# A turn more between scores, spreading and sums in a graph layer's edge loop

## The chip, the cores and the metric

The kernel runs on one core of a Trainium2 chip. The metric is the device time of one execution in microseconds, lower is better; the median of three runs stands for the kernel.

## The reference

A layer norm and ReLU of x (3125 nodes, 64 features), then one attention step over 53,125 edges, and a GRU-like update added to x. Cut to what matters:

```python
edge_index = stack([src, dst]); h = maximum(layernorm(x), 0)
lin_x = h @ W_lin.T + b_lin
feat = concat([h[src], edge_attr, h[dst]], 1)             # 64 + 16 + 64
scores = relu(feat @ W_att1.T + b_att1) @ W_att2.T + b_att2
e = exp(scores - segment_max(scores, src)[src])
msg = segment_sum(e / segment_sum(e, src)[src] * lin_x[dst], src)
gi, gh = h @ W_ih.T + b_ih, msg @ W_hh.T + b_hh            # three gates each
new = (1 - z) * n + z * msg     # r, z: sigmoid of sums, n: tanh; h where a node has no edge
out = x + new
```

## The kernel before

**Scatter stage.** The nodes are split in 25 buckets of 125 (`HI`, `LO`): node n is lane n // 25 of bucket n % 25. Every edge is put into its source's bucket: DVE works out its place, and POOL scatters it to `sorted_rows` in DRAM with 416 indirect DMAs (L406). Each bucket fills whole tiles of 128 edges, 440 tiles in all. Beside this, PE makes two tables of node products (`src_table`, `dst_table`), and `map_tiles` (L895) works out for every tile its bucket (`owner`), its window of `src_table`, and what marks the first tile of a bucket (`apart`).

**Turns.** Then the tiles go through in 55 turns of 8 (`OCT`). The five engines each run their own list of turns, tied by semaphores; the order inside each list is written out by hand in a function `turn(v)`. For tiles of turn i:

- POOL gathers a row of `dst_table` per edge into `got` (L420), 8 indirect DMAs a turn, into one of `GOTS` = 5 buffers; buffer i is free when `scale_rows(i - GOTS)` is done.
- SP loads 8 windows of `src_table` (L377).
- DVE makes one-hot rows of each edge's lane (`make_onehots`, L944), PE turns them and the edge features (`turn_tiles`, L643 and L646), ACT copies them out of PSUM (`keep_turned`, L488 and L489), into `TURNED` = 3 buffers.
- PE makes the hidden layer in four products of two tiles (`hidden_of`, L662 and L665) with two PSUM banks; DVE adds the gathered part (`add_hidden`, L954) and reduces to a score (`score_tiles`, L961); `mask_scores` (L968) ends the turn's scores.
- Scores go back to lanes: split in three bf16 parts by ACT, DVE, ACT, DVE (L505, L973, L509, L978), turned by PE (`turn_scores`, L673), kept by ACT (L515), spread by PE (`spread_scores`, L681 and L685), reduced to the maximum of each lane in each tile by DVE (`find_tops`, L983), and made a running maximum (`find_runs`, L993), with a factor `fade` for what was summed before.
- The running maximum goes back to edges: split likewise (L521, L1007, L525, L1012), PE `shift_edges` (L693), DVE `shift_scores` (L1019, L1020), ACT's exponential (`power_of`, L537), DVE `scale_rows` (L1026), PE `sum_tiles` (L705, with the fp32 one-hot of `keep_onehot_f`, L498), DVE `accumulate` (L1041), and ACT `keep_accs` (L545) copies each tile's running sum into the slot of its bucket in `accs`. A later tile of the same bucket overwrites the slot; so the last one stays.

PSUM is tight. `spread_at` uses banks 5 and 6; `shift_at` lies in bank 5 and `score_T_at` in bank 6. So `turn_scores(i)` waits for `top_made` of i - 1 (L672), and `spread_scores(i)` for `power_from` of i - 1.

In PE's list, turn v holds: the first hidden product of v, the shift of v-2, scores of v-1 turned, the second product, the spread of v-1, the third product, the tiles of v+1 turned, the fourth product, the sums of v-2. In ACT's list the copies of v-4 stand ahead of `keep_turned(v+1)`. The eight addresses of `keep_accs` come as four numbers, each loaded into a register and divided (`pairs_of`, L316), and each copy waits for the copy before it (L544).

After the turns, `accs` is divided by its last column, the gates are made in five groups, and the result is stored.

Of the kernel before, what the change touches and what calls it, by code (L numbers as in the profile page):

```python
# [13 lines left out]
P = 128  # L14
# [25 lines left out]
GOTS = 5  # L40
TURNED = 3
FIRST_PIECE = 2 * OCT
# [8 lines left out]
PAIR_BASE = 32  # L51
MAGIC = 12582912.0
# [38 lines left out]
def gnn_kernel(nc, x, src, dst, rows, pack, out):  # L91
# [5 lines left out]
    with ctx:  # L97
# [27 lines left out]
        owner_pairs = sb("owner_pairs", [1, TILES // 2], I32)  # L125
        accs = sb("accs", [LO, PAIR_BASE, AUG])
# [31 lines left out]
        square = eb("square", [LO, HI, D])  # L158
# [7 lines left out]
        tab_dst = eb("tab_dst", [LO, HI, TAB])  # L166
        edge_w_rest = eb("edge_w_rest", [PAIR, PARTS, 2, H1])
# [10 lines left out]
        row_at = eb("row_at", [1, TILES])  # L178

# [17 lines left out]
        masked = [mb(f"masked{par}", [P, OCT]) for par in range(2)]  # L197
# [237 lines left out]
        def _(act):  # L435
# [65 lines left out]
            def score_high_of(i):  # L501
                act.wait_ge(masked_ready, i + 1)
                if i >= 1:
                    act.wait_ge(score_turned, i)
                s_.activation(score_parts[:, 0, :], masked[i % 2][:, :], ACT.Copy).then_inc(score_high, 1)  # L505
# [33 lines left out]
            def keep_accs(i):  # L539
                at = pairs_of(act, owner_pairs, i)  # L540
                for k in range(OCT):
                    act.wait_ge(acc_made, i * OCT + k + 1)
                    if i * OCT + k:
                        act.wait_ge(accs_kept, i * OCT + k)  # L544
                    s_.activation(accs[:, bass.ds(at[k], 1), :], acc[i % 2][:, k:k + 1, :], ACT.Copy  # L545
                                  ).then_inc(accs_kept, 1)

            def turn(v):
                if 0 <= v - 1 < TURNS:
                    score_high_of(v - 1)  # L550
                if 0 <= v - 2 < TURNS:
                    power_of(v - 2)
                if 0 <= v - 1 < TURNS:
                    score_mid_of(v - 1)
                    keep_score_T(v - 1)
                    keep_onehot_f(v - 1)
                if 0 <= v - 4 < TURNS:
                    keep_accs(v - 4)
# [3 lines left out]
                if 0 <= v - 1 < TURNS:  # L562
                    run_high_of(v - 1)
                    fade_of(v - 1)
                    run_mid_of(v - 1)
# [3 lines left out]
            for v in range(TURNS + 4):  # L569
                turn(v)  # L570
# [27 lines left out]
        def _(pe):  # L598
# [110 lines left out]
            def turn(v):  # L709
                now, last, before = v < TURNS, 0 <= v - 1 < TURNS, 0 <= v - 2 < TURNS  # L710
                if now:
                    hidden_of(v, 0)
                if before:
                    shift_edges(v - 2)
                if last:
                    turn_scores(v - 1)
                if now:
                    hidden_of(v, 1)
                if last:
                    spread_scores(v - 1, 0)  # L720
                    spread_scores(v - 1, 1)
                if now:
                    hidden_of(v, 2)
                if v + 1 < TURNS:
                    turn_tiles(v + 1)
                if now:
                    hidden_of(v, 3)
                if before:
                    sum_tiles(v - 2)

            turn_tiles(0)
            for v in range(TURNS + 2):
# [32 lines left out]
        def _(dve):  # L765
# [129 lines left out]
            def map_tiles():  # L895
# [12 lines left out]
                st.mark(v.scalar_tensor_tensor(out=owner_pairs[:, :], in0=owner[0:1, 1:TILES:2], scalar=float(PAIR_BASE),  # L908
                                               in1=owner[0:1, 0:TILES:2], op0=ALU.mult, op1=ALU.add))
# [55 lines left out]
            def mask_scores(i):  # L965
                tiles = slice(i * OCT, (i + 1) * OCT)
                st.sync()
                v.tensor_tensor(masked[i % 2][:, :], score[:, :], penalty[:, tiles], ALU.add  # L968
                                ).then_inc(masked_ready, 1)

            def split_scores(i):
                dve.wait_ge(score_high, i + 1)
                v.tensor_tensor(score_rest[:, :], masked[i % 2][:, :], score_parts[:, 0, :], ALU.subtract  # L973
# [244 lines left out]
```

## Time and profile before

| | |
|---|---|
| median of 3 runs | 1312.6 us (1312.19 to 1317.79) |
| the profiled execution | 1314.3 us |
| its span, first to last instruction | 1312.3 us |
| PE / weight loads busy | 632.0 / 517.5 us |
| DVE busy | 733.1 us |
| ACT busy | 392.9 us |
| POOL busy | 864.7 us |
| mean granted TensorE clock | 0.856 of full speed |

PE is TensorE's matmul, PEld its weight load, DVE VectorE, ACT ScalarE, POOL GpSimd, SP the engine that issues DMAs. "ACTq" is ACT's sequencer: what it does before an instruction reaches the engine. L12 is line 12 of the kernel. Busy shares over the whole span mix the scatter stage, the turns and the end; a change in the turns has to be read from single turns. An idle time in brackets is the engine's own wait before that instruction, with the one that ended it. A clock of 1.00 in a stretch is 2.4 GHz, 0.50 is 1.2 GHz.

### The profile page before, as it was taken

The numbers are of one execution on the slowest core, as the hardware profiler recorded it, in microseconds if no ns is written. First come the engines' busy times: TensorE is split into PE (matmuls) and PEld (weight loads), VectorE is DVE, ScalarE is ACT, GpSimd is POOL, SyncE is SP. The second block draws the span as 40 slices with busy tenths as digits, with TensorE's granted clock in tenths as the row PEclk, the third lists the DMA queues.
The fourth block names the chain that finished last, engine by engine and source line by source line (L and its number), as shares of the span: only waits on it lengthen the run. The fifth ranks groups of instructions, "written<-read, shape, count | busy, mean of one in ns | idle before, by whom it ended". The sixth has DMA issues, their size and how long they took to land.

```text
span 1312.3 us, 21373 instructions
## 1 busy us (share of the span) xinstructions
PE 632.0 (48%) x5391; PEld 517.5 (39%) x5391; DVE 733.1 (56%) x2912; ACT 392.9 (30%) x1383; POOL 864.7 (66%) x866
## 2 busy tenths in 40 slices
PE   0222122110000000017887888878787888888744
PEld 0100000000000000016776777767676777777633
DVE  8843232322222211015888878887888878878724
ACT  0211111110000000003445545444545445545431
POOL 0777777777777777767777776766676667664001
PEclk9999999999999999996787777877867778778655
DMA  8211010101000000038556555554555545556000
GB/s 284 93 44 32 21 39 15 43 15 38 11 11 11 11 10 11 11 120 285 162 164 162 153 144 152 157 158 132 152 151 158 144 136 163 151 153 124 14 0 24
DMA packets 105072, 126.54 MB, mean 96 GB/s; under 512 B 21159, under 2 KB 88584, under 8 KB 103542
## 3 DMA queue, kind: packets, MB, share of 16 engines
q1 hardware_dynamic: 70230, 69.82, 17.7%
q0 software_dynamic: 34432, 52.44, 16.2%
q10 hardware_dynamic: 288, 2.93, 0.6%
q8 instruction: 44, 0.72, 0.2%
q14 instruction: 78, 0.64, 0.2%
HBM read 107.55 MB, written 17.55 MB: 95 GB/s over the span
## 4 chain that ended last, share of the span: by engine, by line
POOL 32%; PE 28%; issue 16%; DVE 13%; ACT 7%; ACTq 2%; DMA 2%; SPq 0%; DVEq 0%; POOLq 0%
POOL sorted_rows L406 32%; PE psum L662 6%; PE psum L665 6%; PE psum L705 5%; PE psum L685 3%; ACT accs L545 3%; PE psum L681 2%; PE psum L643 2%; DVE weighed L961 2%; DVE acc L1041 2%; DVE hidden L954 2%; PE psum L752 2%; DVE onehot L944 1%; ACT onehot_T L488 1%; ACT feat_T L489 1%
## 5 line engine op out<-in xcount | busy, mean ns | idle before, releaser
L420 POOL DMA_INDIRECT got<-dst_table,entries x440 | 442.7, 1006 | 188.2 <-issue 134.2
L406 POOL DMA_INDIRECT sorted_rows<-pay,addr x416 | 416.0, 1000 | 156.6 <-issue 126.5
L662 PE MATMUL psum<-window,onehot_T 125*128 125x144 bf16 x1320 | 192.4, 266 | 22.2 <-DMA window<-src_table 10.8
L643 PE MATMUL psum<-ident_b,onehot 128*126 128x128 bf16 x440 | 60.7, 285 | 286.0 <-DVE onehot L944 286.0
L665 PE MATMUL psum<-edge_w,feat_T 100*128 100x144 bf16 x1320 | 193.6, 267 | 0.0
L643 PEld LDWEIGHTS psum<-ident_b,onehot 128*126 128x126 bf16 x440 | 52.7, 200 | 287.8 <-DVE onehot L944 287.8
L545 ACT ACTIVATE accs<-acc 125x65 f32 x440 | 113.5, 258 | 154.4 <-DVE acc L1041 77.7
L824 DVE TENSOR_TENSOR edge_rest<-edges,pay 128x256 f32<-128x256 f32 x26 | 11.0, 424 | 252.6 <-ACT pay L446 252.6
L954 DVE TENSOR_TENSOR hidden<-psum,got 128x288 f32<-128x288 f32 x220 | 99.7, 453 | 88.4 <-PE psum L665 69.4
L631 PE MATMUL psum<-wp,hcT 65*128 65x480 f32 x50 | 48.5, 1072 | 180.4 <-ACT hcT L459 180.4
L662 PEld LDWEIGHTS psum<-window,onehot_T 125*128 125x128 bf16 x1320 | 118.2, 117 | 35.3 <-issue 13.0
L665 PEld LDWEIGHTS psum<-edge_w,feat_T 100*128 100x128 bf16 x1320 | 128.5, 119 | 0.0
L1041 DVE SCALAR_TENSOR_TENSOR acc<-acc,fade,psum 125x65 f32<-125x65 f32 x440 | 120.6, 274 | 5.4 <-ACT accs L545 3.1
L705 PE MATMUL psum<-scaled,onehot_f 128*125 128x65 f32 x880 | 118.8, 294 | 2.4 <-DVE scaled L1026 2.4
L961 DVE SCALAR_TENSOR_TENSOR weighed<-hidden,wp 128x144 bf16<-128x144 f32 x440 | 117.4, 303 | 0.2
L705 PEld LDWEIGHTS psum<-scaled,onehot_f 128*125 128x125 f32 x880 | 115.5, 212 | 2.5 <-issue 2.4
L446 ACT ACTIVATE pay<-edges 128x256 bf16<-128x256 f32 x26 | 10.8, 414 | 339.8 <-DMA sorted_rows<-pay,addr 339.8
L631 PEld LDWEIGHTS psum<-wp,hcT 65*128 65x128 f32 x50 | 12.6, 312 | 204.8 <-issue 204.8
L488 ACT ACTIVATE onehot_T<-psum 126x512 bf16<-126x512 bf16 x110 | 65.3, 594 | 90.1 <-PE psum L646 88.7
L983 DVE TENSOR_REDUCE tops<-psum 125x4 f32<-125x512 f32 x110 | 74.9, 681 | 0.2 <-PE psum L685 0.2
L944 DVE TENSOR_TENSOR onehot<-iota_b,local_b 128x1000 bf16<-128x1000 bf16 x55 | 65.7, 1194 | 0.0
L685 PE MATMUL psum<-score_T,sel 24*125 24x128 bf16 x440 | 65.2, 288 | 0.0
(166 smaller groups left out, 973.5 us busy)
## 6 DMA issues: line engine op xcount, KB each, us to landing
window<-src_table SPq DMA_DIRECT2D x440, 108.0 KB
got<-dst_table,entries POOLq DMA_INDIRECT x440
sorted_rows<-pay,addr POOLq DMA_INDIRECT x416, 2.1
entries<-sorted_rows SPq DMA_DIRECT2D x4, 1378.0 KB, 10.6
sorted_rows<-pad_rows SPq DMA_DIRECT2D x2, 1430.0 KB, 12.1
sorted_rows<-pad_rows ACTq DMA_DIRECT2D x2, 1430.0 KB, 12.4
src_table<-tab_split SPq DMA_DIRECT2D x5, 540.0 KB
dst_table<-tab_dst SPq DMA_DIRECT2D x5, 507.8 KB
```

The lines of the kernel that those rows point to most:

```text
L406: g.indirect_dma_start(sorted_rows, bass.IndirectOffsetOnAxis(ap=addr[0:lanes, c * SPAN + k:c * SPAN + k + 1], axis=0), pay[s][0:lanes, k, ...
L420: g.indirect_dma_start(got[s][:, k, :], None, dst_table, bass.IndirectOffsetOnAxis(ap=entries[:, i * OCT + k, C_DST:C_DST + 1].bitcast(U32 ...
L545: s_.activation(accs[:, bass.ds(at[k], 1), :], acc[i % 2][:, k:k + 1, :], ACT.Copy).then_inc(accs_kept, 1)
L643: t.transpose(onehot_ps[q][:, k % QUAD, :], onehot[i % TURNED][:, k, :], ident_b[:, :])
L662: t.matmul(o, onehot_T[i % TURNED][0:LO, k, :], window[par][0:LO, k, part * H1:(part + 1) * H1], start=(part == 0), stop=False)
L665: ins = t.matmul(o, feat_T[par][:, d, :], edge_w[:, part, e, :], start=False, stop=(part == PARTS - 1))
L685: ins = t.matmul(spread_at[q][:, k % QUAD, :], sel[:, k, :], score_T[:, :], start=False, stop=True, skip_group_check=True)
L705: ins = t.matmul(sum_at[q][:, k % QUAD, :], onehot_f[par][:, k, :], scaled[par][:, k, :], start=True, stop=True)
L944: v.tensor_tensor(onehot[i % TURNED][:, :, 0:LO], iota_b[:, 0:LO].unsqueeze(1).broadcast_to((P, OCT, LO)), local_b[:, tiles].unsqueeze(2). ...
L954: v.tensor_tensor(hidden[d][:, :, :], hidden_ps[d % 2], got[s][:, 2 * d:2 * d + 2, 0:H1], ALU.add).then_inc(hidden_read, 1)
L961: st.mark(v.scalar_tensor_tensor(out=weighed[:, k, :], in0=hidden[d][:, e, :], scalar=0.0, in1=const("w2"), op0=ALU.max, op1=ALU.mult, acc ...
L1041: v.scalar_tensor_tensor(out=acc[par][:, k, :], in0=before, scalar=fade[i % FADES][:, k:k + 1], in1=sum_at[k // QUAD][:, k % QUAD, :], op0 ...
```

## The change

`shift_edges`, `power_of`, `scale_rows` and `sum_tiles` run three turns behind the hidden products where it was two, `spread_scores` and everything up to the running maximum two where it was one, `accumulate` four and `keep_accs` five. `turn_scores` stays one turn behind but moves, on PE, from after the first hidden product to after the fourth; on ACT its copy out moves to the end of the turn. `turn_tiles` moves up, behind the second product, and its copies on ACT move ahead of `keep_accs`. One-hots are made two turns ahead. Buffers grow: `GOTS` 6, `TURNED` 5, four `masked`; the first piece of entries holds 24 tiles, was 16. `keep_accs` loads eight slot numbers, one for each tile, and its copies don't wait for one another: a tile's running sum goes to the bucket's slot only if it is the bucket's last tile, otherwise to one of eight spare slots (26 to 33), so that no two copies of a turn write the same place. `map_tiles` makes these numbers. `square` shares memory with `tab_dst`. The diff without unchanged lines, save in the lists of turns:

```diff
@@ -37,9 +37,10 @@
-GOTS = 5
-TURNED = 3
-FIRST_PIECE = 2 * OCT
+GOTS = 6
+TURNED = 5
+MASKS = 4
+FIRST_PIECE = 3 * OCT
@@ -49,6 +50,7 @@
+SLOTS = HI + 1 + OCT
@@ -122,8 +124,8 @@
-        owner_pairs = sb("owner_pairs", [1, TILES // 2], I32)
-        accs = sb("accs", [LO, PAIR_BASE, AUG])
+        slot_of = sb("slot_of", [1, TILES], I32)
+        accs = sb("accs", [LO, SLOTS, AUG])
@@ -164,6 +165,7 @@
+        square = tab_dst[:, :, 0:D]
@@ -176,6 +178,8 @@
+        is_end = eb("is_end", [1, TILES])
+        aside = eb("aside", [1, TILES])
@@ -194,7 +198,7 @@
-        masked = [mb(f"masked{par}", [P, OCT]) for par in range(2)]
+        masked = [mb(f"masked{s}", [P, OCT]) for s in range(MASKS)]
@@ -537,36 +541,40 @@
     s_.activation(scaled[i % 2][:, :, D], power[:, :], ACT.Exp).then_inc(power_ready, 1)
 
 def keep_accs(i):
-    at = pairs_of(act, owner_pairs, i)
+    at = [act.value_load(slot_of[0:1, i * OCT + k:i * OCT + k + 1], min_val=0, max_val=SLOTS - 1)
+          for k in range(OCT)]
+    if i >= 1:
+        act.wait_ge(accs_kept, i)
+    act.wait_ge(acc_made, (i + 1) * OCT)
     for k in range(OCT):
-        act.wait_ge(acc_made, i * OCT + k + 1)
-        if i * OCT + k:
-            act.wait_ge(accs_kept, i * OCT + k)
-        s_.activation(accs[:, bass.ds(at[k], 1), :], acc[i % 2][:, k:k + 1, :], ACT.Copy
-                      ).then_inc(accs_kept, 1)
+        ins = s_.activation(accs[:, bass.ds(at[k], 1), :], acc[i % 2][:, k:k + 1, :], ACT.Copy)
+    ins.then_inc(accs_kept, 1)
 
 def turn(v):
-    if 0 <= v - 1 < TURNS:
+    last, before, third = 0 <= v - 1 < TURNS, 0 <= v - 2 < TURNS, 0 <= v - 3 < TURNS
+    if last:
         score_high_of(v - 1)
-    if 0 <= v - 2 < TURNS:
-        power_of(v - 2)
-    if 0 <= v - 1 < TURNS:
+    if third:
+        power_of(v - 3)
+    if last:
         score_mid_of(v - 1)
-        keep_score_T(v - 1)
-        keep_onehot_f(v - 1)
-    if 0 <= v - 4 < TURNS:
-        keep_accs(v - 4)
+    if before:
+        keep_onehot_f(v - 2)
     if v + 1 < TURNS:
         keep_turned(v + 1, 0)
         keep_turned(v + 1, 1)
-    if 0 <= v - 1 < TURNS:
-        run_high_of(v - 1)
-        fade_of(v - 1)
-        run_mid_of(v - 1)
+    if 0 <= v - 5 < TURNS:
+        keep_accs(v - 5)
+    if before:
+        run_high_of(v - 2)
+        fade_of(v - 2)
+        run_mid_of(v - 2)
+    if last:
+        keep_score_T(v - 1)
 
 keep_turned(0, 0)
 keep_turned(0, 1)
-for v in range(TURNS + 4):
+for v in range(TURNS + 5):
     turn(v)
 
 def keep_norm_T(u):
@@ -707,29 +715,29 @@
         ins.then_inc(summed, 1)
 
 def turn(v):
-    now, last, before = v < TURNS, 0 <= v - 1 < TURNS, 0 <= v - 2 < TURNS
+    now, last = v < TURNS, 0 <= v - 1 < TURNS
+    before, third = 0 <= v - 2 < TURNS, 0 <= v - 3 < TURNS
     if now:
         hidden_of(v, 0)
+    if third:
+        shift_edges(v - 3)
+    if now:
+        hidden_of(v, 1)
+    if v + 1 < TURNS:
+        turn_tiles(v + 1)
     if before:
-        shift_edges(v - 2)
+        spread_scores(v - 2, 0)
+        spread_scores(v - 2, 1)
+    if now:
+        hidden_of(v, 2)
+        hidden_of(v, 3)
     if last:
         turn_scores(v - 1)
-    if now:
-        hidden_of(v, 1)
-    if last:
-        spread_scores(v - 1, 0)
-        spread_scores(v - 1, 1)
-    if now:
-        hidden_of(v, 2)
-    if v + 1 < TURNS:
-        turn_tiles(v + 1)
-    if now:
-        hidden_of(v, 3)
-    if before:
-        sum_tiles(v - 2)
+    if third:
+        sum_tiles(v - 3)
 
 turn_tiles(0)
-for v in range(TURNS + 2):
+for v in range(TURNS + 3):
     turn(v)
 
 def turn_norm(u):
@@ -905,8 +913,14 @@
-    st.mark(v.scalar_tensor_tensor(out=owner_pairs[:, :], in0=owner[0:1, 1:TILES:2], scalar=float(PAIR_BASE),
-                                   in1=owner[0:1, 0:TILES:2], op0=ALU.mult, op1=ALU.add))
+    for k in range(OCT):
+        st.mark(v.memset(aside[:, k:TILES:OCT], HI + 1.0 + k))
+    st.mark(v.memset(is_end[:, TILES - 1:TILES], 1.0))
+    st.link(v.tensor_tensor(is_end[:, 0:TILES - 1], owner[0:1, 1:TILES], owner[0:1, 0:TILES - 1],
+                            ALU.not_equal))
+    st.link(v.tensor_tensor(row_at[:, :], owner[0:1, :], aside[:, :], ALU.subtract))
+    st.link(v.tensor_tensor(row_at[:, :], row_at[:, :], is_end[:, :], ALU.mult))
+    st.link(v.tensor_tensor(slot_of[:, :], row_at[:, :], aside[:, :], ALU.add))
@@ -965,12 +979,12 @@
-    v.tensor_tensor(masked[i % 2][:, :], score[:, :], penalty[:, tiles], ALU.add
+    v.tensor_tensor(masked[i % MASKS][:, :], score[:, :], penalty[:, tiles], ALU.add
...
-    v.tensor_tensor(score_rest[:, :], masked[i % 2][:, :], score_parts[:, 0, :], ALU.subtract
+    v.tensor_tensor(score_rest[:, :], masked[i % MASKS][:, :], score_parts[:, 0, :], ALU.subtract
...
@@ -1031,7 +1045,7 @@
-        dve.wait_ge(accs_kept, (i - 1) * OCT)
+        dve.wait_ge(accs_kept, i - 1)
@@ -1044,67 +1058,69 @@
         yield
 
 def turn(v):
-    now, last, before = v < TURNS, 0 <= v - 1 < TURNS, 0 <= v - 2 < TURNS
-    accs_of = accumulate(v - 3) if 0 <= v - 3 < TURNS else iter(())
+    now, last = v < TURNS, 0 <= v - 1 < TURNS
+    before, third = 0 <= v - 2 < TURNS, 0 <= v - 3 < TURNS
+    accs_of = accumulate(v - 4) if 0 <= v - 4 < TURNS else iter(())
     if now:
         if last:
             dve.wait_ge(masked_ready, v)
         add_hidden(v, 0)
     if last:
         split_scores(v - 1)
-    if before:
-        shift_scores(v - 2)
+    if third:
+        shift_scores(v - 3)
     next(accs_of, None)
+    if now:
+        score_tiles(v, 0)
     if last:
         split_scores_last(v - 1)
-    if now:
-        score_tiles(v, 0)
-    next(accs_of, None)
-    if v + 1 < TURNS:
-        make_onehots(v + 1)
     next(accs_of, None)
     if now:
         add_hidden(v, 1)
     next(accs_of, None)
-    if before:
-        scale_rows(v - 2)
+    if v + 2 < TURNS:
+        make_onehots(v + 2)
+    next(accs_of, None)
+    if third:
+        scale_rows(v - 3)
     next(accs_of, None)
     if now:
         score_tiles(v, 1)
     next(accs_of, None)
-    if last:
-        find_tops(v - 1, 0)
+    if before:
+        find_tops(v - 2, 0)
     next(accs_of, None)
     if now:
         add_hidden(v, 2)
     next(accs_of, None)
-    if last:
-        find_tops(v - 1, 1)
-        find_runs(v - 1)
+    if before:
+        find_tops(v - 2, 1)
+        find_runs(v - 2)
     if now:
         score_tiles(v, 2)
-    if last:
-        find_fade(v - 1)
-        split_run(v - 1)
+    if before:
+        find_fade(v - 2)
+        split_run(v - 2)
     if now:
         add_hidden(v, 3)
-    if last:
-        split_run_last(v - 1)
+        score_tiles(v, 3)
+    if before:
+        split_run_last(v - 2)
     if now:
-        score_tiles(v, 3)
         mask_scores(v)
     for _ in accs_of:
         pass
 
 take_entries(0)
 make_onehots(0)
-for i in range(TURNS + 3):
+make_onehots(1)
+for i in range(TURNS + 4):
     turn(i)
     for n in range(1, 1 + PIECES):
         if i == max(0, tiles_in[n].start // OCT - AHEAD):
             take_entries(n)
 
-dve.wait_ge(accs_kept, TILES)
+dve.wait_ge(accs_kept, TURNS)
 den_v = accs[:, 0:HI, D]
 v.tensor_scalar(none_f[:, :], den_v, 0.5, None, ALU.is_lt).then_inc(none_f_ready, 1)
 st.link(v.tensor_scalar(den[:, :], den_v, 0.5, None, ALU.max))
```

## Rows read from the trace of the kernel before

**Rows 1.** The page's slices (40 equal parts): granted TensorE clock, tenths of full speed.
```profile
PEclk9999999999999999996787777877867778778655
```

**Rows 2.** Mask L968: all 55 instructions, then the second by the timeline (start, us).
```profile
L968 DVE TENSOR_TENSOR masked<-score,penalty x55: 166/166/200, 594.9 to 1231.9; 128x8 f32<-128x8 f32 x55
...
611.52 0.17 DVE L968 TENSOR_TENSOR masked<-score,penalty 128x8 f32<-128x8 f32 x1
```

**Rows 3.** Groups of 640 to 1240 us: busy, mean ns | idle before, releaser.
```profile
L420 POOL DMA_INDIRECT got<-dst_table,entries x392 | 395.2, 1008 | 169.0 <-issue 115.4 <-DVE scaled L1026 53.6
```

**Rows 4.** Waits of 640 to 1240 us: total us, times, longest.
```profile
PE psum L673 <- DVE score_parts L978: 79.7, 51, 2.0
...
ACT accs L545 <- DVE acc L1041: 71.7, 95, 1.4
...
ACT accs L545 <- ACT accs L545: 69.1, 315, 0.5
```

**Rows 5.** Windows: stretch, length, busy of PE, PEld, DVE, ACT, POOL, clock, DMA.
```profile
940.47:951.20 10.73, 7.76 (x98) 6.67 (x95) 9.43 (x44) 5.60 (x21) 6.09 (x7) 1.00 0.57 156
...
951.20:964.18 12.98, 11.56 (x95) 10.28 (x95) 9.69 (x44) 6.20 (x22) 9.36 (x10) 0.61 0.49 134
```

**Rows 6.** Timeline of PE, a turn at full clock: start, length, idle before.
```profile
941.89 0.23 PE L673 MATMUL psum<-ident_b,score_parts 128*24 128x128 bf16 x1 [1.37 <-DVE score_parts L978]
...
942.05 0.36 PE L662 MATMUL psum<-window,onehot_T 125*128 125x144 bf16 x3
...
942.82 0.38 PE L681 MATMUL psum<-onehot_T,outside_b 126*125 126x512 bf16 x1
...
944.23 0.36 PE L662 MATMUL psum<-window,onehot_T 125*128 125x144 bf16 x3
...
946.44 1.90 PE L705 MATMUL psum<-scaled,onehot_f 128*125 128x65 f32 x16
...
949.05 0.35 PE L662 MATMUL psum<-window,onehot_T 125*128 125x144 bf16 x3 [0.71 <-issue]
...
950.53 0.35 PE L693 MATMUL psum<-run_parts,onehot_T 125*128 125x3 bf16 x8 [0.57 <-DVE run_parts L1012]
```

**Rows 7.** Timeline of PE, the next turn, at the low level.
```profile
952.62 0.28 PE L673 MATMUL psum<-ident_b,score_parts 128*24 128x128 bf16 x1 [1.73 <-DVE score_parts L978]
...
952.83 0.54 PE L662 MATMUL psum<-window,onehot_T 125*128 125x144 bf16 x3
...
954.24 0.63 PE L681 MATMUL psum<-onehot_T,outside_b 126*125 126x512 bf16 x1
...
958.07 0.63 PE L643 MATMUL psum<-ident_b,onehot 128*126 128x128 bf16 x4
...
960.79 2.50 PE L705 MATMUL psum<-scaled,onehot_f 128*125 128x65 f32 x16
...
963.12 0.35 PE L662 MATMUL psum<-window,onehot_T 125*128 125x144 bf16 x3
```

**Rows 8.** Timeline of DVE: first add_hidden of a turn; the copy behind its tops.
```profile
940.47 0.46 DVE L954 TENSOR_TENSOR hidden<-psum,got 128x288 f32<-128x288 f32 x1 [1.72 <-PE psum L665]
...
947.79 0.15 DVE L992 COPY runs<-runs 125x1 f32<-125x1 f32 x1
```

**Rows 9.** ACT's queue: register loads (L316) and address work (L545), ns min/median/max.
```profile
L316 ACTq TENSOR_LOAD <-owner_pairs x220: 271/276/470, 636.2 to 1255.6; - x110
...
L316 ACTq FUSED_REGOPS  x220: 147/150/175, 636.7 to 1256.0; - x110
...
L545 ACTq FUSED_REGOPS  x440: 82/86/93, 638.6 to 1259.6; - x147
```

**Rows 10.** Timeline of ACT in the drain: copies that start and end a set.
```profile
1250.70 0.26 ACT L545 ACTIVATE accs<-acc 125x65 f32 x1 [2.09 <-DVE acc L1041]
...
1256.38 0.26 ACT L545 ACTIVATE accs<-acc 125x65 f32 x1 [2.08 <-issue]
...
1259.70 0.26 ACT L545 ACTIVATE accs<-acc 125x65 f32 x1 [0.22 <-ACT accs L545]
```

More of the change, by code:

```diff
@@ L157, in gnn_kernel @@
         edge_rest = eb("edge_rest", [P, SPAN, ED])
-        square = eb("square", [LO, HI, D])
         mean = eb("mean", [LO, HI])
@@ L504, in score_high_of @@
                     act.wait_ge(score_turned, i)
-                s_.activation(score_parts[:, 0, :], masked[i % 2][:, :], ACT.Copy).then_inc(score_high, 1)
+                s_.activation(score_parts[:, 0, :], masked[i % MASKS][:, :], ACT.Copy).then_inc(score_high, 1)
             def score_mid_of(i):
@@ L1019, in shift_scores @@
                 st.link(v.tensor_reduce(shift[:, :], shift_at, AX.X, ALU.add))
-                v.tensor_tensor(power[:, :], masked[i % 2][:, :], shift[:, :], ALU.subtract
+                v.tensor_tensor(power[:, :], masked[i % MASKS][:, :], shift[:, :], ALU.subtract
                                 ).then_inc(power_from, 1)
```

## The prediction

> **What bounds the kernel now.** I read the page's slices first, then the waits of the long middle stage, then single turns. The slices show two stages: a scatter stage in which only POOL is busy, up to about 575 us, then the turns, in which PE and DVE stand at 7 to 8 tenths and the granted TensorE clock flickers between its two levels [rows 1]. The change touches the turns. The mask, issued once a turn, is the pace marker: 55 of them, the second at 611.52 us and the last at 1231.9, so 53 steps of (1231.9 - 611.5) / 53 = 11.71 us [rows 2]. The step before the second is longer, since the first gathers are still arriving; I leave it alone.
>
> No engine is full for 11.71 us. POOL issues 8 gathers a turn: busy 395.2 and issue time 115.4 for 392 of them gives 1.303 us each, 10.4 us a turn; it also waits 53.6 us for `scaled` [rows 3]. DVE is busy 9.4 of 10.73 us [rows 5]. PE's one large wait is `turn_scores` on `score_parts`: 79.7 us in 51 turns, 1.56 us each, and behind it in PE's queue stand three of the turn's four hidden products [rows 4]. ACT loses 71.7 + 69.1 us around the copies of running sums, 2.8 us a turn [rows 4].
>
> Two turns show what ends each. The one at full clock (1.00, 2.4 GHz) takes 10.73 us, the one at mean 0.61 takes 12.98, PE busy 11.56 of it [rows 5]. In the first, PE idles 1.37 us before `turn_scores` and, at its end, 0.71 us before the next turn's first hidden product, waiting for ACT's `keep_turned`, which is queued behind the copies. So the full-clock turn is set by ACT and the slow one by PE. Work per turn on PE at full clock, from starts: a hidden product 942.82 - 942.05 = 0.77, scores turned 0.16, both spreads 1.41, tiles turned (946.44 - 944.23) - 2 x 0.77 = 0.67, sums 1.90, shift 0.35 [rows 6]. Total 4 x 0.77 + 0.16 + 1.41 + 0.67 + 1.90 + 0.35 = 7.6. At the low level (1.2 GHz): hidden 1.41, spreads (958.07 - 954.24) - 1.41 = 2.42, tiles 2.72 - 1.41 = 1.31, sums 2.5, and about 0.9 for scores and shift (an estimate, twice their full-clock sum less a little): 12.8 [rows 7].
>
> **The change, part by part.** *Later spread, shift and sums.* PE no longer waits early in the turn for a chain DVE - ACT - DVE of the same turn; the 1.56 us go. Next is what comes late instead. `turn_scores(v-1)` now stands after the fourth hidden product, and it still waits for both halves of `tops` of turn v-2, which DVE now makes in turn v, after its third `add_hidden`. Behind that wait on PE are the sums and the next turn's first hidden product, for which DVE waits. That is a loop. DVE's part: from a turn's first `add_hidden` to the end of the second `tops` is 947.79 - 940.47 = 7.32 us for the same set of instructions, of which about 0.17 was a wait for `score_mid` that the new order covers: 7.15 [rows 8]. PE's part at full clock: 0.16 + 1.90 + 0.77, and 0.1 + 0.15 for the hand-overs (an estimate from gaps between neighbouring rows). Loop 7.15 + 2.83 + 0.25 = 10.2 us. At the low level PE's part is 0.2 + 2.5 + 1.41 = 4.1: loop 11.5. A turn wholly at the low level would be PE's own 12.8, with no idle in it.
>
> *One-hots two turns ahead.* Same 55 instructions, moved; the extra one before turn 0 (1.2 us) lies in the time in which DVE waits for the first gathers. Six `got` buffers against one turn more of life: the gather's distance in turns from its use is as before, so POOL's floor stays 10.4. Cost 0.
>
> *Copies of running sums.* Before: 4 register loads a turn, each 0.276 us with 0.150 of register work and an assertion behind it, which with the gaps is 0.53 each, 2.1 us [rows 9]; then 8 copies at the spacing of 0.48 that the wait for the copy before forces ((1259.70 - 1256.38) / 7 = 0.474); a whole set is 5.68 us in the drain, from 1250.70 to 1256.38 [rows 10]. After: 8 loads, not divided into two numbers. If the 0.150 of register work was the division alone, a load costs 0.276 + 0.018 + gaps, 0.36, in all 2.9 us; if it stays, 8 x 0.53 = 4.3. Copies without the wait: lower bound 0.16 (a 0.26 us copy overlaps its neighbour by 0.1), upper 0.26 + 0.09 of register work; I take 0.2, the sequencer's 0.09 and its gaps, 1.6 us. I take 0.36 for the load, since nothing is left to divide. A set is then 4.5 us against 5.7, and it has moved behind `keep_turned`, so PE never waits for it. ACT's chain within a full-clock turn, from the first `add_hidden`: power and score parts done at 1.2, one-hots to 2.4, `keep_turned` to 3.9 (its sequencer is 0.8 ahead), loads from 3.1 to 6.0, copies to 7.6, `run_high` done at 7.9. DVE asks for `run_high` at 7.15 + 0.2 + 0.46 + 0.38 = 8.2. Covered, with 0.3 to spare. With loads at 0.53, `run_high` comes at 9.3 and a turn is 8.2 + 1.1 + 1.35 for the fourth `add_hidden`, its scores and the mask = 10.7; where the tiles are turned at the low clock (1.3 + 1.41 us later) 11.4 to 11.6.
>
> The Trainium skill, page "Runtime: NRT & Kernel Launch", section "Instruction fetch mechanics", gives about 200 ns for a register load; the 276 ns of rows 9 is higher and comes from this engine and tile, so the row decides. By the page's figure eight loads would be 0.6 us shorter and nothing in the sum would move, because this chain is covered.
>
> *Small things.* The added DVE steps in `map_tiles` lie in the scatter stage, which POOL alone sets; 0. Window loads keep their wait and have over a turn of slack; 0. The drain has one turn more of ACT work: five sets of copies after the last mask in place of four. Before, 4 sets and the work between them took 1231.9 to 1259.96, 28.1 us [rows 2, 10]; after, 5 x 4.5 and about 6.5 of the rest, 29: +1 us. With slow loads 5 x 5.9: +8 us.
>
> **The clock.** Full clock fell after PE had idled 0.71 + 0.57 + 1.73 us in a few us, and rose again after unbroken work; 1.37 us alone didn't lower it [rows 6, 7]. In the new full-clock turn PE is done with its fourth hidden product at about 4.6 us (0.77 + 0.67 + 1.41 + 2 x 0.77 and 0.2) and then idles until 7.2: one gap of 2.6 us. I expect it to lower the clock about as often as now. Then sums and first hidden product run slow (11.5 us), after which the slow work eats the gap of the next turn, which ends at 10.2 to 11 at risen clock. A pair 11.5 + 10.2 is 10.85 a turn; some pairs stay slow longer. **I take 10.9 us.**
>
> **Sum.** Against the profiled execution, 1314.3 us (span 1312.3 and 2.0 around it): 53 x (11.71 - 10.9) = 42.9 off, drain +1: 1272.4. The median of the runs is 1312.6, 1.7 under it: **1271 us**.
>
> **Rivals.**
> (A) The forecast, 10.6 to 11.3 a turn: 1255 to 1292. Chance 0.50.
> (B) The gap doesn't lower the clock. Then the loop is 10.2, and POOL's 10.4 is the bound: 1314.3 - 53 x 1.31 + 1 - 1.7 = 1244. For it: PE's busy share at full clock rises only a little (7.6 of 10.4), against it that the gap is longer than any now. 0.12.
> (C) ACT's loads keep 0.53 us and become the bound, 11.4 a turn: 1314.3 - 53 x 0.31 + 8 - 1.7 = 1304. For it: the register work could be the address and the assertion, not the division. 0.14, nearly all of it faster.
> (D) The other side: the `tops` wait on PE, 2.6 us in one piece, takes the clock down in most turns, and the sums, the first hidden product and all before the next gap run at the low level. A wholly low turn is 12.8, a good one 10.4; break-even with 11.71 is (11.71 - 10.4) / 2.4 = 55% low turns. At 75%: 12.2 a turn, 1314.3 + 26 + 1 - 1.7 = 1340. Against it: a low turn has no idle in it, and unbroken work raised the clock within about 10 us. 0.13.
> The Trainium skill, page "TensorE: Matmul & The Clock Gate", part 1, says that the slow level is the default and activity releases it; by that rule 75% low turns with PE never idle can't last. The trace agrees as far as the slow turn of rows 7 goes, whose clock rose at its end.
> (E) The change moves the wait and wins nothing: `tops` for `score_parts`, mean turn 11.65 to 11.8. 1309 to 1318. 0.11.
>
> **How the numbers follow.** About 0.5% (6.5 us) is what a measurement of this kernel can tell from no change. Faster: A, B and 0.13 of C, 0.75. Same: E and the rest of C, 0.12. Slower: D, 0.13. The range takes B's time, A and C, with some us of E's edge: 1242 to 1308.
>
> **What would show it.** In the waits of the new turns: `turn_scores` waits for `tops`, once a turn, about 2.5 us at full clock and near 0 at the low; the wait on `score_parts` is gone, ACT's self-waits too. Load spacing on ACT's queue 0.36; copies 0.2. Masks 10.9 apart, in two kinds, 10.2 to 10.5 and about 11.5. No 12.9 us turns. DVE waits for its first hidden product, hardly for `run_high`. Wrong, if DVE's waits name ACT (C), if the mean clock of the turns is above 0.9 (B) or below 0.7 (D), or if gathers keep DVE waiting, which would mean that POOL's floor has risen above 10.4.

## The result, and the profile after

The changed kernel takes 1309.07 us, the kernel before 1314.35 in the same runs: a ratio of 0.9944 (95% interval 0.9928 to 0.996). It is faster, by 0.6% where 3% were forecast, and its time lies above the range (1242 to 1308) by 1 us. The profiled execution has a span of 1307.8 us against 1312.3.

The clock of the slices, and the mask's 55 instructions with the second of them (as [rows 1] and [rows 2]; the mask is L982 now):

```profile
PEclk9999999999999999997878777788778877787655
...
L982 DVE TENSOR_TENSOR masked<-score,penalty x55: 159/167/241, 594.6 to 1217.7; 128x8 f32<-128x8 f32 x55
...
608.15 0.17 DVE L982 TENSOR_TENSOR masked<-score,penalty 128x8 f32<-128x8 f32 x1
```

The 53 steps from the second mask to the last take (1217.7 - 608.15) / 53 = 11.50 us; they took 11.70 in [rows 2]. So the span can be laid out in four parts. The second mask is 3.4 us earlier (611.52 to 608.15), the 53 steps bring 10.8, the stretch from the last mask to `none_f` goes from 28.1 to 34.5 us and takes 6.4 back, and what follows `none_f` goes from 52.3 to 55.6 and takes 3.3 back. 3.4 + 10.8 - 6.4 - 3.3 = 4.5, as between the spans.

The waits of 640 to 1240 us (total us, times, longest), the lines that answer [rows 3, 4]:

```profile
ACT accs L550 <- DVE acc L1055: 136.3, 45, 3.5
POOL got L424 <- issue: 112.4, 352, 1.3
...
PE psum L681 <- DVE tops L997: 99.5, 51, 3.2
DVE hidden L968 <- PE psum L673: 89.8, 40, 3.3
POOL got L424 <- DVE scaled L1040: 42.2, 42, 2.8
```

PE's wait of 79.7 us for `score_parts` is gone, and a wait of 99.5 us for `tops` stands in its place, once a turn. DVE waits for a hidden product 89.8 us (62.0 before). POOL still waits for `scaled` once in nearly every turn, so it doesn't set the pace. ACT's wait ahead of the copies is its register loads, named by the view for the semaphore beside them; ACT has that time, as will be seen.

One pair of turns, as [rows 5] (stretch, length, busy of PE, PEld, DVE, ACT, POOL, clock, DMA):

```profile
1049.38:1059.63 10.25, 8.97 (x98) 7.80 (x95) 9.32 (x43) 4.91 (x21) 6.44 (x7) 0.84 0.42 115
1059.63:1072.35 12.72, 9.95 (x104) 9.07 (x101) 9.30 (x44) 5.12 (x22) 9.96 (x10) 0.76 0.75 203
```

And PE in the second of them, the timeline's columns being start, length and idle before:

```profile
1063.83 0.35 PE L673 MATMUL psum<-edge_w,feat_T 100*128 100x144 bf16 x3
1066.95 0.27 PE L681 MATMUL psum<-ident_b,score_parts 128*24 128x128 bf16 x1 [2.77 <-DVE tops L997]
1067.15 3.62 PE L713 MATMUL psum<-scaled,onehot_f 128*125 128x65 f32 x16
1070.56 0.57 PE L670 MATMUL psum<-window,onehot_T 125*128 125x144 bf16 x3
1070.92 0.57 PE L673 MATMUL psum<-edge_w,feat_T 100*128 100x144 bf16 x3
```

This is the loop of the prediction. PE is done with the fourth hidden product at 1064.18, idles 2.77 us, and comes out of the gap at the low level. The sums take 1070.56 - 1067.15 = 3.41 us until the next product starts, and DVE, whose mask was issued at 1068.92, gets the first hidden product only at 1072.35:

```profile
1068.92 0.17 DVE L982 TENSOR_TENSOR masked<-score,penalty 128x8 f32<-128x8 f32 x1
1072.35 0.46 DVE L968 TENSOR_TENSOR hidden<-psum,got 128x288 f32<-128x288 f32 x1 [3.26 <-PE psum L673]
```

In the 10.25 us turn before, the clock had risen, the gap is shorter and the sums are quick:

```profile
1056.63 0.22 PE L681 MATMUL psum<-ident_b,score_parts 128*24 128x128 bf16 x1 [1.28 <-DVE tops L997]
1056.78 1.96 PE L713 MATMUL psum<-scaled,onehot_f 128*125 128x65 f32 x16
```

The loop closes in every turn, but the turns don't come in two kinds. From one first `add_hidden` to the next, the 50 turns from 629.89 to 1209.50 us take 10.14 to 12.75 us, 11.59 in the mean. In 18 of them the sums run at full clock (1.77 to 1.85 us to the start of the next product), in 18 all or nearly all of them at the low level (3.11 to 3.42), and in the 14 others the level changes within them (2.11 to 2.95). The next product starts at the low level in 34 of the 50.

### The profile page after: what moved, and what is told of

Its sections match the earlier page's. It is cut to its first block, busy times and chain, and to the rows that moved or that the text cites. A ratio compares the mean times of both kernels' runs of the same rounds, so it can differ in the third digit from the quotient of the medians.

```text
span 1307.8 us, 21659 instructions
## 1 busy us (share of the span) xinstructions
PE 621.3 (48%) x5391; PEld 518.5 (40%) x5391; DVE 724.1 (55%) x2926; ACT 344.6 (26%) x1383; POOL 865.2 (66%) x866
## 4 chain that ended last, share of the span: by engine, by line
POOL 31%; DVE 23%; PE 19%; issue 18%; ACT 3%; ACTq 2%; DMA 2%; SPq 0%; DVEq 0%; POOLq 0%
POOL sorted_rows L410 31%; PE psum L713 10%; DVE acc L1055 7%; DVE onehot L958 4%; DVE weighed L975 3%; DVE tops L997 3%; PE psum L673 3%; PE psum L670 3%; ACTq L544 2%; PE psum L760 2%; DVE hidden L968 1%; DVE own L796 1%; ACT onehot_f L502 1%; DMA window<-src_table 1%; PE psum L681 1%
## 5 line engine op out<-in xcount | busy, mean ns | idle before, releaser
L670 PE MATMUL psum<-window,onehot_T 125*128 125x144 bf16 x1320 | 185.7, 259 | 19.3 <-DMA window<-src_table 12.3
L651 PE MATMUL psum<-ident_b,onehot 128*126 128x128 bf16 x440 | 53.5, 262 | 286.7 <-DVE onehot L958 286.7
L673 PE MATMUL psum<-edge_w,feat_T 100*128 100x144 bf16 x1320 | 186.6, 259 | 0.0
L968 DVE TENSOR_TENSOR hidden<-psum,got 128x288 f32<-128x288 f32 x220 | 99.1, 451 | 115.0 <-PE psum L673 96.1
L651 PEld LDWEIGHTS psum<-ident_b,onehot 128*126 128x126 bf16 x440 | 46.9, 180 | 288.2 <-DVE onehot L958 288.2
L713 PE MATMUL psum<-scaled,onehot_f 128*125 128x65 f32 x880 | 153.7, 348 | 2.4 <-DVE scaled L1040 2.4
L713 PEld LDWEIGHTS psum<-scaled,onehot_f 128*125 128x125 f32 x880 | 144.3, 258 | 7.7 <-issue 2.4
L670 PEld LDWEIGHTS psum<-window,onehot_T 125*128 125x128 bf16 x1320 | 118.4, 116 | 24.0 <-DMA window<-src_table 12.9
L673 PEld LDWEIGHTS psum<-edge_w,feat_T 100*128 100x128 bf16 x1320 | 123.1, 115 | 0.0
L550 ACT ACTIVATE accs<-acc 125x65 f32 x440 | 71.2, 244 | 173.6 <-DVE acc L1055 136.3
L450 ACT ACTIVATE pay<-edges 128x256 bf16<-128x256 f32 x26 | 10.8, 414 | 336.3 <-DMA sorted_rows<-pay,addr 336.3
L681 PE MATMUL psum<-ident_b,score_parts 128*24 128x128 bf16 x55 | 12.5, 227 | 103.7 <-DVE tops L997 103.7
## 6 DMA issues: line engine op xcount, KB each, us to landing
entries<-sorted_rows SPq DMA_DIRECT2D x4, 1352.0 KB, 12.4
```

The source lines that it names most:

```text
L550: ins = s_.activation(accs[:, bass.ds(at[k], 1), :], acc[i % 2][:, k:k + 1, :], ACT.Copy)
L651: t.transpose(onehot_ps[q][:, k % QUAD, :], onehot[i % TURNED][:, k, :], ident_b[:, :])
L670: t.matmul(o, onehot_T[i % TURNED][0:LO, k, :], window[par][0:LO, k, part * H1:(part + 1) * H1], start=(part == 0), stop=False)
L673: ins = t.matmul(o, feat_T[par][:, d, :], edge_w[:, part, e, :], start=False, stop=(part == PARTS - 1))
L713: ins = t.matmul(sum_at[q][:, k % QUAD, :], onehot_f[par][:, k, :], scaled[par][:, k, :], start=True, stop=True)
L968: v.tensor_tensor(hidden[d][:, :, :], hidden_ps[d % 2], got[s][:, 2 * d:2 * d + 2, 0:H1], ALU.add).then_inc(hidden_read, 1)
```

## The experiments

Three theories stood against each other first. **L**: the wait for `tops` stands in PE's queue ahead of the sums and the next turn's first hidden product, so DVE's part of a turn and PE's sums add up instead of overlapping, and the gap lowers the clock exactly for these sums. **R1**: ACT's eight register loads set the turn. **R2**: PE's own work at the low clock does, in whatever order. The table gives, for all kernels, the median, the ratio to the kernel before in the same runs with its interval, the mean distance of masks ((last - first) / 54) and the stretch from the last mask to the span's end.

| kernel | us | ratio | per turn | after last mask |
|---|---|---|---|---|
| before | | 1 | 11.80 | 80.4 |
| changed | 1309.1 | 0.9944 (0.9928 to 0.996) | 11.54 | 90.1 |
| e1_sums_first | 1258.0 | 0.9546 (0.9508 to 0.9583) | 10.59 | 87.8 |
| e2_tops_early | 1256.2 | 0.9531 (0.9491 to 0.957) | 10.57 | 89.7 |
| e3_pairs | 1301.4 | 0.9872 (0.9829 to 0.9915) | 11.53 | 84.0 |
| e4_warm | 1257.1 | 0.9531 (0.9481 to 0.9581) | 10.60 | 90.6 |
| e5_first_pairs | 1253.4 | 0.9513 (0.949 to 0.9537) | 10.67 | 80.8 |
| e6_half_gathers | 1209.8 | 0.9178 (0.9148 to 0.9208) | 9.93 | 78.7 |
| e7_half_sums | 1269.2 | 0.9631 (0.9601 to 0.9662) | 10.87 | 87.7 |
| e8_copies_alone | 1302.1 | 0.9907 (0.9871 to 0.9944) | 11.53 | 78.9 |
| e9_order_alone | 1310.0 | 0.9951 (0.9932 to 0.9969) | 11.47 | 91.0 |
| e10_all_three | 1247.6 | 0.9474 (0.9459 to 0.9489) | 10.55 | 80.7 |
| e11_five_bufs | 1244.5 | 0.9436 (0.9397 to 0.9475) | 10.59 | 77.4 |

**Sums ahead of the turned scores.** One swap in PE's list of the changed kernel.

```diff
+    if third:
+        sum_tiles(v - 3)
     if last:
         turn_scores(v - 1)
-    if third:
-        sum_tiles(v - 3)
```

> The changed kernel with one swap in PE's list: the sums of v-3 ahead of the turned scores of v-1. Theory L (the wait for tops stands in PE's queue ahead of the sums and the next first hidden product, so that DVE's 7.15 us and PE's 1.96 to 3.4 us of sums add up in one loop): the sums now run in the gap, the loop loses them, turns go from 11.5 to 10.4 to 10.9 us, total 1250 to 1275 us. Rival R1 (ACT's eight register loads, 0.53 us each, set the turn): nothing changes, 1303 to 1311. Rival R2 (PE's own work at the low clock sets it, in whatever order): within 10 us of the changed kernel.

1258.0 us: 51 us off by two lines, at the place that theory L names. R1 and R2, which leave the turn as it was, are out: ACT's loads and PE's work are the same. Its waits from 640 to 1190 us:

```profile
POOL got L424 <- issue: 120.1, 394, 0.3
...
DVE hidden L968 <- DMA got<-dst_table,entries: 27.0, 23, 3.2
```

POOL no longer waits for `scaled`; DVE waits for gathered rows, which it did nowhere in the turns of the changed kernel. The turns now go at POOL's pace: from 640 to 1140 us it is busy 383.89 us with 381 gathers and spends the other 116.1 us issuing them, 10.5 us for eight.

```profile
640.00:1140.00 500.00, 429.75 (x4527) 373.92 (x4525) 446.23 (x2047) 238.96 (x995) 383.89 (x381) 0.85 0.62 167
```

**Both tops early on DVE.** PE's list as changed; on DVE the second `tops` stands right behind the first.

```diff
-    if now:
-        score_tiles(v, 1)
-    next(accs_of, None)
     if before:
         find_tops(v - 2, 0)
     next(accs_of, None)
+    if before:
+        find_tops(v - 2, 1)
+    next(accs_of, None)
     if now:
+        score_tiles(v, 1)
+    next(accs_of, None)
+    if now:
         add_hidden(v, 2)
-    next(accs_of, None)
     if before:
-        find_tops(v - 2, 1)
         find_runs(v - 2)
```

> The changed kernel with the second tops on DVE moved ahead of score_tiles 1 and add_hidden 2; PE's and ACT's lists untouched. Theory L: the loop is shorter by what it was moved past, 0.46 + 0.37 + 2 x 0.19 = 1.2 us; low turns 12.7 -> 11.5, full-clock turns stay at POOL's 10.3 to 10.4, mean 10.8 to 11.1, total 1275 to 1290. R1: 1303 to 1311. R2: within 10 us of the changed kernel.

1256.2 us, 19 us under the range expected, so the theory's size was too small. DVE's part is 5.9 us where it was 7.1, as expected, and three of the four turns whose sums run wholly at the low level take 11.4 to 11.7 us, near the 11.5 expected; but there are only these four. The shorter gap is the likely reason; no run separates it from the shorter loop. The mean clock of 640 to 1140 us is 0.86, where the changed kernel has 0.79. The windows, the changed kernel first, then this one:

```profile
640.00:1140.00 500.00, 414.21 (x4094) 373.10 (x4094) 401.51 (x1852) 214.94 (x903) 360.36 (x358) 0.79 0.56 154
```

```profile
640.00:1140.00 500.00, 424.25 (x4559) 374.27 (x4559) 442.04 (x2066) 237.93 (x1000) 383.96 (x381) 0.86 0.62 168
```

**A gap filled.** 24 products without use in front of the turned scores, and ahead of them a wait until DVE has read the sums that lie in the same PSUM bank.

```diff
+    if now and v >= 4:
+        pe.wait_ge(acc_made, (v - 4) * OCT + QUAD)
+        for _ in range(24):
+            t.matmul(banks[2][:, 384:512], ident_b[:, :], ident_b[:, :], start=True, stop=True)
     if last:
         turn_scores(v - 1)
```

> The changed kernel with 24 extra 128 x 128 bf16 products (into unused PSUM columns, 1.3 us at full clock) ahead of the turned scores, in the gap in which PE waits for tops; the result isn't used. Theory L with the gap of 2.8 us as what lowers the clock: the gap falls to 1.4 us, the clock of the turns rises from 0.79 to over 0.9, 12.7 us turns go, mean 10.4 to 10.8, total 1255 to 1280. If the clock falls for another reason, the extra work costs 1 to 2.6 us in low turns and the total is 1310 to 1360.

More work, and 52 us less time than the changed kernel: 1257.1. From 986 to 1069 us the clock stays at 1.00 for eight turns of 10.29 us, and it stood at 1.00 from 648 to 864 us too. It isn't cured: from 864 to 972 us the mean is 0.89, with turns of up to 13.0 us, although no gap there is over 1.72 us. What lowers it there, no run tells. The windows of this kernel, and the gap in one turn:

```profile
986.42:1068.75 82.33, 70.24 (x956) 63.67 (x954) 74.53 (x346) 40.14 (x168) 62.83 (x65) 1.00 0.63 171
640.00:1140.00 500.00, 435.97 (x5686) 395.67 (x5684) 444.74 (x2051) 238.31 (x996) 382.63 (x386) 0.96 0.62 169
```

```profile
1052.44 1.50 PE L737 MATMUL psum<-ident_b 128*128 128x128 bf16 x24
1055.46 0.22 PE L681 MATMUL psum<-ident_b,score_parts 128*24 128x128 bf16 x1 [1.52 <-DVE tops L1001]
1055.60 1.96 PE L713 MATMUL psum<-scaled,onehot_f 128*125 128x65 f32 x16
```

The order that puts the sums behind `tops` is still there, and costs next to nothing once the clock holds: the loop is 10.3 then, no longer than the 10.5 of POOL. So the order makes the gap and puts the sums behind it, and the fall of the clock in the gap makes it expensive. It takes both.

**Half of the sums.** After the first two turns only every second tile is summed: the kernel leaves out half of the sums, and its output isn't the layer's.

```diff
-    for k in range(q * QUAD, (q + 1) * QUAD):
+    for k in range(q * QUAD, (q + 1) * QUAD, 1 if i < 2 else 2):
```

> The changed kernel with half of the sums' products left out after the first two turns (four of eight tiles a turn are not summed). It measures the term that the sums have in the loop: 16 passes take 1.96 us at full clock and 3.4 at the low, so low turns lose 1.7 us, 12.7 -> 11.0, full-clock turns stay at 10.3, mean 10.5 to 10.9, total 1250 to 1278. With the low sums at 2.5 us, as was predicted, they would lose 1.25. R1 (ACT's loads set the turn): 1303 to 1311.

1269.2 us, within what was expected: taking half of the sums off the changed kernel takes 40 us off. It shows that the sums are in the loop. The total doesn't tell their size at the low level: with every second turn at the low level a mean turn loses 0.85 us by the 3.4 and 0.62 by the 2.5, and it lost 0.67; and POOL, busy or issuing for all of 640 to 1140 us here, cuts the gain off. The rows tell it. Between products at the low level (0.57), the half takes 718.89 - 717.15 = 1.74 us, so the whole takes 3.48:

```profile
716.33 0.57 PE L673 MATMUL psum<-edge_w,feat_T 100*128 100x144 bf16 x3
716.96 0.26 PE L681 MATMUL psum<-ident_b,score_parts 128*24 128x128 bf16 x1
717.15 1.94 PE L713 MATMUL psum<-scaled,onehot_f 128*125 128x65 f32 x8
718.89 0.56 PE L670 MATMUL psum<-window,onehot_T 125*128 125x144 bf16 x3
```

**Four pair loads for eight single ones.** `map_tiles` packs the slot numbers in pairs (not shown).

```diff
-    at = [act.value_load(slot_of[0:1, i * OCT + k:i * OCT + k + 1], min_val=0, max_val=SLOTS - 1)
-          for k in range(OCT)]
+    at = []
+    for k in range(QUAD):
+        two = act.value_load(slot_pairs[0:1, i * QUAD + k:i * QUAD + k + 1], min_val=0, max_val=34 * 34 - 1)
+        at += [two % 34, two // 34]
```

> The changed kernel with the eight slot numbers loaded as four pairs and divided, as before the change; copies and spare slots untouched. A load costs 0.53 us either way, so 2.1 us less ACT work a turn. Theory L: turns stay at 11.5, the drain alone gets shorter, 3 to 5 sets of 2.1 us: 1299 to 1303. R1: the turns get shorter as well, by 0.5 to 1 us each: 1255 to 1280.

1301.4 us, as expected. The turns don't move (11.53 against 11.54), what follows the last mask is 6 us shorter. So the loads aren't what sets the turns, and they are what lengthens the drain. On ACT's queue of the changed kernel (ns, min/median/max) a load is followed by the same 147 ns of register work although nothing is divided, as [rows 9]; the copies' own is down from 86 to 46, and at 86 again with pairs, so the division sits there:

```profile
L544 ACTq TENSOR_LOAD <-slot_of x440: 271/275/472, 645.5 to 1250.1; - x147
L544 ACTq FUSED_REGOPS  x440: 147/147/169, 646.0 to 1250.4; - x147
...
L550 ACTq FUSED_REGOPS  x440: 46/46/57, 650.0 to 1251.7; - x147
```

The last sets of copies, in the changed kernel and with pairs, show the period at which the drain runs: 5.17 us and 3.38 us a set (5.68 in [rows 10]).

```profile
1240.40 1.29 ACT L550 ACTIVATE accs<-acc 125x65 f32 x8 [4.21 <-issue]
1245.57 1.28 ACT L550 ACTIVATE accs<-acc 125x65 f32 x8 [3.89 <-issue]
1250.74 1.42 ACT L550 ACTIVATE accs<-acc 125x65 f32 x8 [3.89 <-issue]
```

```profile
1241.68 1.29 ACT L554 ACTIVATE accs<-acc 125x65 f32 x8 [2.08 <-DVE acc L1061]
1245.06 1.29 ACT L554 ACTIVATE accs<-acc 125x65 f32 x8 [2.08 <-issue]
```

**The two parts of the change, each alone.** The copies' part on the old orders (spare slots, eight loads, eight copies without waits between; the diff is against the kernel before), and the new orders with the old `keep_accs` (the same lines the other way round on the changed kernel):

```diff
-    at = pairs_of(act, owner_pairs, i)
-    for k in range(OCT):
-        act.wait_ge(acc_made, i * OCT + k + 1)
-        if i * OCT + k:
-            act.wait_ge(accs_kept, i * OCT + k)
-        s_.activation(accs[:, bass.ds(at[k], 1), :], acc[i % 2][:, k:k + 1, :], ACT.Copy
-                      ).then_inc(accs_kept, 1)
+    at = [act.value_load(slot_of[0:1, i * OCT + k:i * OCT + k + 1], min_val=0, max_val=SLOTS - 1)
+          for k in range(OCT)]
+    if i >= 1:
+        act.wait_ge(accs_kept, i)
+    act.wait_ge(acc_made, (i + 1) * OCT)
+    for k in range(OCT):
+        ins = s_.activation(accs[:, bass.ds(at[k], 1), :], acc[i % 2][:, k:k + 1, :], ACT.Copy)
+    ins.then_inc(accs_kept, 1)
```

> The kernel before with the copies' part alone: spare slots, eight loads, eight copies without waits between; all lists of turns as before. A set is 8 x 0.53 + 8 x 0.11 = 5.1 us against 2.1 + 3.8 = 5.9, and keep_turned stands behind it: full-clock turns get 0.5 to 0.8 us shorter, turns at the low clock don't, the drain 4 x 0.6: 1290 to 1303 on the time of before of 1314. If loads cost more than the waits they replace: 1314 to 1330.

> The changed kernel with the copies' part undone: four pair loads and eight copies that wait for one another; one turn more and all orders as changed. Theory L: ACT has the time for it in the turns (it idles over 2 us each), which stay at 11.5; the drain's five sets are 5.9 in place of 5.1 us, so 0 to 4 us over the changed kernel: 1305 to 1315, that is: the order alone wins next to nothing over the kernel before, since the wait for tops takes what the wait for score_parts gave. If the order were what brought the gain and the copies only harmless, it would be at 1300 or less.

The copies alone give 0.9907, the order alone 0.9951, both together 0.9944, the first two within what was expected. The gains don't add. In the old order the copies bring 0.27 us a turn (11.80 to 11.53). In the new one the loop through `tops` sets the turns, and the copies aren't in it: 11.47 with the old copies, 11.54 with the new. The order's drain is 11 us longer (91.0 against 80.4 after the last mask), which is more than half of what its turns bring. The intervals of the three overlap in part; that copies alone are better than both isn't shown beyond doubt.

**What bounds after the repair.** First the swap and the pairs in one kernel, then that kernel with half of the gathers left out after the sixth turn (DVE's waits count them accordingly, and the output isn't the layer's):

> Both edits that helped: sums ahead of the turned scores on PE, and the eight slot numbers loaded as four pairs. Theory L: the turns are already at POOL's pace (10.5 us), so the pairs add only the drain's gain, as they did alone (about 8 us): 1247 to 1253 us. If the loads had a part in the turns: below 1243.

1253.4 us, 0.4 us over what was expected. The stretch after the last mask lost 7 us, as expected; the turns came out 0.08 us longer each, which gives 4 of them back. POOL is busy or issuing throughout here too; its gathers took 1.015 us each where they took 1.008 with the swap alone, which is 0.06 us a turn. What made them slower, no run tells.

```diff
-    for k in range(OCT):
+    for k in range(0, OCT, 1 if i < GOTS else 2):
         g.indirect_dma_start(
```

> The kernel of both edits, but after the first six turns only the even four of a turn's eight tiles are gathered (the odd ones keep what lies in the buffer, so part of the gathering is left out). If POOL's issue pace (8 x 1.30 us) is what now bounds the turns: they fall to DVE's own 9.5 us or the clock's limit, total 1195 to 1225. If PE or DVE already bound them: within 8 us of the kernel of both edits.

1209.8 us, and masks 9.93 us apart: POOL's gathers were the bound of the repaired kernel (10.67 us a turn), and the next bound is 0.7 us below. DVE is the nearest to full there, 431.18 us busy in 460; that it is the bound wasn't tested:

```profile
640.00:1100.00 460.00, 412.67 (x4413) 360.41 (x4412) 431.18 (x1998) 236.82 (x979) 190.21 (x194) 0.85 0.51 137
```

**All three edits, and five buffers.** Sums first, tops early and pairs:

> Sums ahead of the turned scores, both tops early on DVE, and pairs. POOL's pace of 10.4 to 10.5 us a turn already bounds the turns with one of the two, so the second adds little: 1243 to 1254 us, turns 10.4 to 10.5. A clear gain over the kernel with two edits (below 1240) would mean that POOL isn't the bound.

1247.6 us, with the turns at 10.55 as with one edit: POOL's pace. The last kernel also takes the sixth `got` buffer back:

```diff
-GOTS = 6
+GOTS = 5
```

> The kernel of all three edits with five buffers for the gathered rows in place of six. Every kernel with the changed order ends 3.3 us later after its last result than the two with the old order, in POOL's last step. If the sixth buffer (and its two semaphores) is behind that, the stretch from none_f to the end goes from 55.6 to 52.3 us and the total from 1248 to 1244 or 1245, provided that five are enough: POOL then waits for scaled one turn earlier, which has over a turn of slack. If it is the order, it stays at 55.6. If five are too few, the turns get longer: over 1252.

1244.5 us, the best here, 5.6% under the kernel before (0.9397 to 0.9475). Five buffers are enough, as POOL never waits for one for longer than the 0.3 us between its gathers. And the 3.3 us at the end follow the buffers, not the order: e8_copies_alone, old order and five buffers, has 4.25 us as well, and e9_order_alone, with six, has 7.52. POOL's last step, which all engines wait for, with six and with five:

```profile
L99 POOLq DRAIN  x1: 7517/7517/7517, 1238.7 to 1238.7; - x1
```

```profile
L99 POOLq DRAIN  x1: 4248/4248/4248, 1238.3 to 1238.3; - x1
```

Six buffers with half of the gathers left out (e6_half_gathers) take 5.88, where the same kernel with all of them takes 7.52, so the number of gathers counts too. Why one buffer and its two semaphores more make the step longer, no run here tells.

## Why the prediction was wrong

**The mechanism was right.** The wait for `tops` took the place of the wait for `score_parts`; it is 2.77 us after a stretch at full clock, where 2.6 was worked out; the turn whose sums run at full clock is 10.25 us, where 10.2 stood; the clock falls in the gap; and a slow start of a turn eats part of its gap (1.28 and 0.88 us). Neither the copies (C) nor POOL (B) became the bound. D's slow sums did come, wholly or nearly so in 18 of 50 turns, but not its 75% of low turns. E, almost no gain, was nearest in time (1309 to 1318); C's 11.4 a turn is nearer to the 11.50 measured than E's 11.65, but the pairs rule its mechanism out. The time missed the range by only 1 us because the range reached to E's edge, which is no merit of the forecast.

**The step that failed is the price of the slow half of the pair, its sums first: 3.41 us, not 2.5.** The 2.5 was the row at 960.79 in [rows 7], and that row ends at 963.29, while the next row, at 963.12, already shows hidden products at the full-clock length of 0.35. The clock had risen inside it. The trace of before has sums wholly at the low level, in its last turns, 1232.99 - 1229.64 = 3.35 us to the start of the next product, and the prediction didn't look there:

```profile
1229.28 0.57 PE L665 MATMUL psum<-edge_w,feat_T 100*128 100x144 bf16 x3
1229.64 3.56 PE L705 MATMUL psum<-scaled,onehot_f 128*125 128x65 f32 x16
1232.99 0.40 PE L693 MATMUL psum<-run_parts,onehot_T 125*128 125x3 bf16 x8
```

A bound from the other rows was at hand as well: hidden products go from 0.77 to 1.41 (x 1.83), and 1.90 x 1.83 is 3.5. The same 2.5 stands in the 12.8 us of a wholly low turn; with 3.4 that is 13.7.

With 3.4 the low loop is 7.15 + 0.25 + 0.2 + 3.4 + 1.41 = 12.4 us, and 12.7 was measured; the other 0.3 is mainly the first hidden product, which takes 1.78 us to DVE's start at the low level, not 1.41 + 0.15. The forecast also had the low level in every second turn. The means show what each part did:

| part of the loop, us | forecast, mean of the pair | measured, mean of the 50 turns |
|---|---|---|
| DVE, first `add_hidden` to the second `tops` | 7.15 | 7.13 |
| hand-over and turned scores | 0.28 | 0.30 |
| sums | 2.20 | 2.57 |
| first hidden product to DVE's start | 1.24 | 1.59 |
| turn | 10.87 | 11.59 |

So the step "I take 10.9" fell by the sums for one half, and for the other by the product behind them, longer at either level (1.05 and 1.78 us, not 0.92 and 1.56) and low in 34 of 50 turns. By the masks, whose 53 steps take in two early turns of under 9 us, the miss is 11.50 - 10.9 = 0.6 us, x 53 = 32 us. "Two kinds" of mask distances and none of 12.9 us didn't come out either: nine of the 53 are longer than 12.9, up to 13.65.

**The drain** was +1 in the sum and +6.4 in the trace. The load stayed at 0.53 us, the upper end of its bounds. The reason for the lower end, that nothing is left to divide, was wrong: the register work behind a load doesn't depend on it. There is one set more, and the last ones follow each other at 5.17 us, not at 4.5. The copies' spacing was 0.15 us (1.29 us for eight, each 0.24 long), not 0.2, which gave some of it back; the 0.11 in the expectation of e8_copies_alone was read too low. The cover in the turns held, as the pairs showed.

**The end** was +3.3, and nothing in the prediction looked there. `GOTS` had been costed at nothing with an eye on POOL's turns only.

The sum: 32 for the turns, 5 for the drain and 3 for the end are 40 us too few; the second mask, 3.4 us earlier than before, gave some of it back. 1271 + 40 - 3 is 1308, and 1309 was measured. Beside its runs of 1312.6, on which the forecast stood, the changed kernel would be at 0.9944 x 1312.6 = 1305.

## What to carry to other kernels

An engine that waits in the middle of its list delays all that is queued behind; before a wait is moved, list what will stand behind it, and put there what nobody waits for. Here the sums had their inputs and were held for 1.95 us a turn (99.5 us in 51) behind a transposition that nobody needed yet; two swapped lines were worth 51 us, about ten times the whole change. A duration for TensorE at its low level is taken only from a row whose neighbours on both sides are at that level too, and the whole trace is searched for one; and an idle gap is priced with the slower work that follows it, not with its own length.

## What was not expected of the hardware

- Useless work made the kernel faster: 24 products of 128 x 128 a turn, in a gap of 1.95 us on average, raised the mean clock of the turns from 0.79 to 0.96 and took 52 us off.
- In the changed kernel, from 637 to 1207 us, the sums took 1.77 to 1.85 us behind the 18 gaps of 0.75 to 1.70 us, 2.11 to 3.11 behind the 15 gaps of 1.85 to 2.35, and 3.22 to 3.42 behind the 17 gaps of 2.41 to 3.19. With the gap filled (e4_warm), one of 1.52 us, at 907.07, was followed by sums of 2.90 us: the length of the gap isn't all.
- A register load on ACT's sequencer takes 0.53 us with its register work and assertion, whether it brings one number or two.
- Copies to slots known by register follow each other at 0.15 us where nothing is waited for, and at 0.47 where each waits for the one before.
- POOL's last step is 7.5 us with six gather buffers and 4.25 with five, and 5.88 with six and half of the gathers left out.
